# First attention of a two-layer kernel: one of eight heads is ranked by pairwise comparisons on TensorE and ScalarE

### What is the reference?

```python
scores = jnp.einsum('bhqd,bhkd->bhqk', qh, kh)
probs = jax.nn.softmax(scores, axis=-1)
rank = jnp.argsort(jnp.argsort(-attention_weight, axis=-1), axis=-1)
top_mask = (rank < TOP_K).astype(probs.dtype)          # TOP_K = 32
probs = probs * top_mask
probs = probs / (jnp.sum(probs, axis=-1, keepdims=True) + RENORM_EPS)
out = jnp.einsum('bhqk,bhkd->bhqd', probs, vh)
...
out = (out - mu) * jax.lax.rsqrt(var + LN_EPS) * gamma + beta
```

### Which lines change?

From the fifth tile on, head 7 is no longer ranked on VectorE. Its weights are loaded apart (`awp`), and split by POOL and PE into three bf16 parts (`high(a)`, `high(r)`, `low`), transposed so that keys lie on the partitions. A matrix `differ` of +1 and -1 gives, for one unit, 128 differences of pairs of keys for 4 tiles (512 tokens) on PE; ACT takes the Sign of them with a small bias that breaks ties; a matrix `gather` sums the signs of each key in PSUM. Sixteen units give all pairs of a group of four tiles, so three groups make 48 units. They are spread over the iterations 2 to 12, in four slots of each. The sum's sign says whether a key is one of the 32, and it is transposed back to `winner`.

The order of the loops changes also: x is transposed two tiles ahead, ACT does the exponentials at the head of its iteration, DVE takes the maximum of the next tile's scores at the end of its own, the scores use one PSUM bank instead of two, and so do the products with V. That frees banks 3, 4 and part of 7. Some other evictions move to bank 5, and some semaphores are merged.

```diff
+    HD = 7
+    RANKED = ((4, 8), (8, 12), (12, 16))
+    RK0, NU_R = RANKED[0][0], 16
+    UNITS_AT = {2: (1, 2, 1, 2), 3: (1, 2, 1, 2), 4: (1, 2, 1, 0), 5: (1, 1, 1, 1), 6: (1, 1, 1, 1), 7: (1, 1, 1, 2),
+                8: (1, 1, 1, 0), 9: (1, 1, 1, 1), 10: (1, 1, 1, 1), 11: (1, 1, 1, 2), 12: (1, 1, 1, 0)}
+    WL_AT = [4, 8, 12]
+    TT_AT = {2: 8, 3: 10, 6: 12, 7: 14}
...
 # DVE
+            def half_heads(t, half):
+                n = H0 if t < RK0 else HD
+                return range(-(-n // 2)) if half == 0 else range(-(-n // 2), n)
...
-                for h in range(half * HALF, (half + 1) * HALF):
+                for h in half_heads(t, half):
                     last = V.max(top8[:, r % 2, h], src[:, h * S2:(h + 1) * S2])
...
-            for t in range(3):
+            for t in range(4):
                 norm0_stats(t)
...
+                if it == 0:
+                    score_max(0)
                 if top:
-                    score_max(it)
                     top_replace(it, 1, 1)
...
                     output_stats(it - 1)
+                if it + 1 < NT:
+                    score_max(it + 1)
                 if top:
                     top_replace(it, 3, 1)
...
 # POOL
+                    pool.wait_ge(rank_ready, DONE[f"l{g}"])
+                    nc.gpsimd.tensor_scalar(p0[:, u, HD * S2:], winner[:, g % 2, t - RANKED[g][0]], 0.0, None, ALU.is_gt)
+                    link(nc.gpsimd.tensor_scalar(p0[:, u, 0:HD * S2], w0[:, u, 0:HD * S2], LOWEST, None, ALU.is_equal))
+            def remainders(t0, t1):
...
+                link(nc.gpsimd.tensor_tensor(r, a, high(a), ALU.subtract))
+                nc.gpsimd.tensor_tensor(low[:, i:i + t1 - t0], r, high(r), ALU.subtract).then_inc(rem_ready, 1)
...
 # PE
+            def rank_step(n):
+                if n >= 2:
+                    pe.wait_ge(signed, n - 1)
+                if n < len(UNIT_SLOTS):
...
+                    matmul(PS[3 + n % 2][:], differ[:, j], terms[:, g % 2, 0], stop=False)
+                    matmul(PS[3 + n % 2][:], differ[rows, j], terms[rows, g % 2, 1], start=False).then_inc(differed, 1)
+                if n >= 2:
...
+                    last = matmul(PS[7][0:S2], gather[:, j], signs[:, (n - 2) % 4], start=(j == 0), stop=(j == NU_R - 1))
...
+            x_transpose(0)
             queries0(0)
+            x_transpose(1)
+            differences()
             for it in range(NT + 1):
                 if it + 1 < NT:
                     queries0(it + 1)
+                rank_steps(it, 0)
                 t = it - 1
...
                     last.then_inc(p0_tr, 1)
+                if it + 2 < NT:
+                    x_transpose(it + 2)
+                if it in TT_AT:
+                    pe.wait_ge(xT_ready, it + 3)
+                    pe.wait_ge(rem_ready, 2 + sorted(TT_AT).index(it))
+                    for i in range(2):
+                        last = terms_transpose(TT_AT[it] + i,
+                                               PS[6][:].bitcast(BF16)[:, 512 + i * 2 * P:512 + (i + 1) * 2 * P])
+                    last.then_inc(rank_tr, 1)
...
+                rank_steps(it, 1)
...
+                rank_steps(it, 2)
+                rank_steps(it, 3)
+                if it in WL_AT:
+                    pe.wait_ge(xT_ready, it + 3)
+                    winner_transpose(WL_AT.index(it))
...
 # ACT
+            def sign_units(it, slot):
+                for n, at in enumerate(UNIT_SLOTS):
+                    if at == (it, slot):
+                        act.wait_ge(differed, n + 1)
+                        nc.scalar.activation(signs[:, n % 4], PS[3 + n % 2][:], ACT.Sign,
+                                             bias=tie[:, n % NU_R:n % NU_R + 1]).then_inc(signed, 1)
             for it in range(NT + 4):
+                if it < NT:
+                    u = it % 2
+                    act.wait_ge(nmax0, it + 1)
...
+                if it == 0:
+                    for q in range(2):
+                        act.wait_ge(rank_tr, DONE[f"d{q}"])
+                        nc.scalar.activation(differ[:, 8 * q:8 * (q + 1)].rearrange("p j n -> p (j n)"), PD[:],
+                                             ACT.Copy).then_inc(rank_ready, 1)
+                    act.wait_ge(rank_tr, DONE["s"])
+                    nc.scalar.activation(gather.rearrange("p j k -> p (j k)"), PS[7][:].bitcast(BF16),
+                                         ACT.Copy).then_inc(rank_ready, 1)
...
+                sign_units(it, 0)
...
+                if it + 2 < NT:
+                    evac_x(it + 2)
...
+                sign_units(it, 1)
...
+                sign_units(it, 2)
...
+                sign_units(it, 3)
```

More of the change, by code:

```diff
@@ L19 @@
 MASKED = -1e30
+TINY = 1.1754943508222875e-38
 ROUND = 12582912.0
@@ L61, in flamingo_kernel @@
     NXT, NY = 5, 3
+    HD = 7
[3 more added lines that the diff above has]
+                8: (1, 1, 1, 0), 9: (1, 1, 1, 1), 10: (1, 1, 1, 1), 11: (1, 1, 1, 2), 12: (1, 1, 1, 0)}
+    UNIT_SLOTS = [(it, s) for it in UNITS_AT for s in range(4) for _ in range(UNITS_AT[it][s])]
+    WL_AT = [4, 8, 12]
+    TT_AT = {2: 8, 3: 10, 6: 12, 7: 14}
+    EVENTS = ["d0", "d1", "s", "t0", 8, 10, "w0", "l0", 12, 14, "w1", "l1", "w2", "l2"]
+    RANK_GROUP = {t: g for g, (t0, t1) in enumerate(RANKED) for t in range(t0, t1)}
+    EVAC_IT = {t: it for it, t in TT_AT.items()} | {f"l{g}": it for g, it in enumerate(WL_AT)}
+    DONE = {name: i + 1 for i, name in enumerate(EVENTS)}
+    assert len(UNIT_SLOTS) == NU_R * len(RANKED)
     KEEP_X, KEEP_H, KEEP_E = (7, 8), (12, 20), 40
@@ L84, in sem @@
             return stack.enter_context(nc.semaphore(name))
-        PS = [stack.enter_context(nc.psum_tensor(f"bank{i}", [P, 512], F32)) for i in range(8)]
+        PS = [stack.enter_context(nc.psum_tensor(f"bank{i}", [P, 512], F32)) for i in range(3)]
+        PD = stack.enter_context(nc.psum_tensor("bank34", [P, 1024], F32))
+        PS += [PD[:, 0:512], PD[:, 512:1024]]
+        PS += [stack.enter_context(nc.psum_tensor(f"bank{i}", [P, 512], F32)) for i in range(5, 8)]
         X = sb("X", [P, NT, D])
@@ L241, in flamingo_kernel @@
         ld_aw = [sem(f"ld_aw{i}") for i in range(3)]
+        ld_awp = [sem(f"ld_awp{i}") for i in range(2)]
+        rem_ready = sem("rem_ready")
+        rank_tr = sem("rank_tr")
+        rank_ready = sem("rank_ready")
+        differed = sem("differed")
+        signed = sem("signed")
         ld_wattn = sem("ld_wattn")
@@ L508, in _ @@
             rstd(0, 2, 3, 1e-5, rs0_ready)
+            rstd(0, 3, 4, 1e-5, rs0_ready)
             pool.wait_ge(ld_ctxd, 16 * 4)
@@ L528, in _ @@
                     keep_top(it - 1)
+                if it == 1:
+                    remainders(*RANKED[0])
                 t = it - 2
@@ L698, in queries0 @@
                     pe.wait_ge(xT_ready, t)
+                held = [e for e in EVAC_IT if EVAC_IT[e] < t - 2]
+                if held:
+                    pe.wait_ge(rank_ready, max(DONE[e] for e in held))
                 for c in range(DC):
@@ L701, in queries0 @@
                 last.then_inc(x_tr, 1)
+            def queries0(t):
+                u, b = t % 2, t // TB
                 pe.wait_ge(xT_ready, t + 1)
@@ L710, in queries0, with differences @@
                 last.then_inc(scores0, 1)
+            def differences():
+                pe.wait_ge(consts, 2)
+                for q in range(2):
+                    if q == 1:
+                        pe.wait_ge(rank_ready, DONE["d0"])
+                    for b in range(2):
+                        d0 = (2 * q + b) * 8
+                        matmul(PS[3 + b][:].rearrange("p (d k) -> p d k", k=S2), band[0:S2],
+                               band[0:S2, 0:S2].unsqueeze(1).to_broadcast([S2, 8, S2]), stop=False)
+                        for d in range(8):
+                            last = matmul(PS[3 + b][:, d * S2:(d + 1) * S2], nband[0:S2],
+                                          band[0:S2, d0 + d + 1:d0 + d + 1 + S2], start=False,
+                                          stop=(d == 7 and d0 + 8 < S2 // 2))
+                        if d0 + 8 == S2 // 2:
+                            twice = PS[3 + b][:, 8 * S2 - S2 // 2:8 * S2]
+                            matmul(twice, nband[0:S2], band[0:S2, S2 // 2:S2], start=False, stop=False)
+                            last = matmul(twice, band[0:S2], band[0:S2, S2:S2 + S2 // 2], start=False)
+                    last.then_inc(rank_tr, 1)
+                pe.wait_ge(rank_ready, DONE["d1"])
+                for j in range(NU_R):
+                    last = nc.tensor.transpose(PS[7][:].bitcast(BF16)[:, j * S2:(j + 1) * S2], differ[0:S2, j],
+                                               ident_b[0:S2, 0:S2])
+                last.then_inc(rank_tr, 1)
@@ new lines, in terms_transpose @@
+            def terms_transpose(t, bank):
+                a, r, i = awp[:, t - RK0:t - RK0 + 1], rem[:, (t - RK0) % 4:(t - RK0) % 4 + 1], (t - RK0) % 4
```

(109 more changed lines are left out.)

194 lines of the change are left out of this document (121 added, 73 removed).

### Where does the old version spend its time?

The page is one execution under the profiler, slowest core; times in us unless marked ns, Lnnn a source line. Parts: engine busy times, 40 slices in busy tenths (PEclk is TensorE's granted clock), DMA queues, the critical chain, the costliest instruction groups (busy, mean ns, idle before and its releaser), DMA issues.

```text
span 617.4 us, 11685 instructions
## 1 busy us (share of the span) xinstructions
PE 421.8 (68%) x2862; PEld 327.1 (53%) x2865; DVE 484.7 (79%) x2474; ACT 322.6 (52%) x879; POOL 362.7 (59%) x642
## 2 busy tenths in 40 slices
PE   4334475444455347979799798753999999999900
PEld 2222353332334223335688686531699999999900
DVE  6999999999999945996799999976056655666626
ACT  4333554444433538983467555412367777777600
POOL 6766677666886542626533245557367777777630
PEclk9965565555555559996899998865999999999955
DMA  8940011000000000000893000000223222222139
GB/s 219 242 118 17 19 27 26 18 18 18 18 18 2 1 0 2 1 0 2 279 367 150 18 19 19 19 20 10 45 47 75 74 73 75 69 70 70 60 112 323
DMA packets 52627, 42.54 MB, mean 69 GB/s; under 512 B 29288, under 2 KB 47376, under 8 KB 52176
## 3 DMA queue, kind: packets, MB, share of 16 engines
q1 hardware_dynamic: 45664, 29.40, 16.4%
q0 software_dynamic: 4768, 10.28, 5.3%
q10 hardware_dynamic: 2128, 2.10, 1.1%
HBM read 32.07 MB, written 9.70 MB: 68 GB/s over the span
## 4 chain that ended last, share of the span: by engine, by line
DVE 27%; POOL 10%; issue 9%; PE 7%; ACT 4%; DMA 3%; DVEq 3%; SPq 0%; POOLq 0%; ACTq 0%
PE bank L679 6%; POOL rsx L664 4%; DVE oT L1743 3%; DVE wT L1818 3%; POOL slot_table L641 3%; DVE o_t L1807 3%; DVE nmax L1623 2%; DVE st L1831 2%; DVEq L1805 2%; DMA WR<-result 2%; ACT R L1190 2%; DVE EPB L1626 1%; DVE tmp L1826 1%; POOL rsx L663 1%; DVE mvx L1832 1%
## 5 line engine op out<-in xcount | busy, mean ns | idle before, releaser
L679 PE MATMUL bank<-K,xT 128*128 128x256 f32 x64 | 32.2, 657 | 69.1 <-ACT xT L1066 69.1
L679 PEld LDWEIGHTS bank<-xT,EPB 128*128 128x128 f32 x624 | 75.6, 192 | 3.5 <-issue 1.5
L679 PE MATMUL bank<-xT,EPB 128*128 128x128 f32 x624 | 76.1, 275 | 1.1 <-ACT xT L1279 1.1
L1356 DVE MATCH_REPLACE8 EPB<-top,EPB 128x64 f32<-128x64 f32 x384 | 75.3, 204 | 0.0
L679 PE MATMUL bank<-R,K 128*128 x312 | 73.6, 379 | 0.0
L476 POOL TENSOR_SCALAR rs<-mv 128x1 f32<-128x1 f32 (+1 forms) x68 | 15.4, 226 | 89.3 <-DVE mv L1397 38.6
L679 PEld LDWEIGHTS bank<-K,xT 128*128 128x128 f32 x64 | 18.3, 315 | 77.9 <-ACT xT L1066 75.2
L679 PEld LDWEIGHTS bank<-R,K 128*128 128x128 f32 x312 | 56.3, 190 | 6.1
L1339 DVE MAX8 top<-EPB 128x8 f32<-128x64 f32 x384 | 54.3, 204 | 0.0
L1818 DVE SCALAR_TENSOR_TENSOR wT<-tmp,mvx,R 128x256 f32<-128x256 f32 x39 | 19.7, 505 | 43.7 <-POOL rsx L664 43.7
L672 POOL DMA_INDIRECT wT<-tokens,tab x39 | 41.5, 1064 | 15.9 <-DMA tab<-slot_table 8.5
(11 more groups left out here) (254 smaller groups left out, 1260.4 us busy)
## 6 DMA issues: line engine op xcount, KB each, us to landing
WR<-in_fside_Bx8xSxS_dram SPq DMA_DIRECT2D x16, 256.0 KB, 3.0
WR<-in_L_ffn_w_dram SPq DMA_DIRECT2D x2, 2048.0 KB, 12.3
R<-in_L_ffn_w_dram SPq DMA_DIRECT2D x2, 2048.0 KB, 21.6
X<-in_x_dram SPq DMA_DIRECT2D x4, 512.0 KB, 5.4
tokens<-XN SPq DMA_DIRECT2D x16, 128.0 KB, 1.7
WR<-result SPq DMA_DIRECT2D x3, 512.0 KB, 8.3
WR<-result ACTq DMA_DIRECT2D x3, 512.0 KB, 9.0
out_dram<-X SPq DMA_DIRECT2D x3, 512.0 KB, 7.1
```

Of the source, the lines that this page charges most:

```text
L679: return nc.tensor.matmul(out, lhsT, rhs, start=start, stop=stop)
L1356: last = V.match_replace(w0[:, t % 2, h * S2:(h + 1) * S2], top8[:, r % 2, h], src[:, h * S2:(h + 1) * S2], LOWEST)
```

### How fast was the old version?

| | before |
|---|---|
| device time, median of 3 | 620.76 us (620.38 to 621.88) |
| the profiled execution, its time / its span | 619.32 us / 617.4 us |
| DVE busy | 484.7 us (79%) |
| PE busy | 421.8 us (68%) |
| POOL busy | 362.7 us (59%) |
| ACT busy | 322.6 us (52%) |
| mean granted clock of PE | 0.778 |

### What was expected?

The prediction took VectorE to bound the kernel where the change acts: 15.8 us saved less 7 us given back in stalls and at the start, some 9 us gained, so 612 us, with a range of 604 to 621.

### Did it help?

New time over old: 1.029, so slower.

The kernel became slower: 638.58 us (median of 4, 634.76 to 641.68) against 620.57 us before (median of 4, 619.26 to 621.88). The ratio is 1.029, with a 95% interval of 1.023 to 1.035. The profiled execution took 638.84 us, its span 636.6 us. Two kernels of the experiments, the one that doesn't wait for the winners and the one with a unit moved, had one run each, the profiled one, in a slower state of the chip: their medians include it, their ratios leave it out.

What follows compares the result with a forecast made beforehand.

Steps and rivals of the forecast that it cites:

- VectorE's saving: Ranking on VectorE: a head no longer needing four MAX8 and MATCH_REPLACE8 rounds saves 1.3 us, twelve heads 15.8 us.
- the 2.1 us of slack of the product with V: A tile's V product ended at 135.4 and the denominator used it at 137.54; about 1.6 us of that goes.
- The price of a unit: Each of 48 units: one 128x512 Sign on ScalarE, 0.60 us, and three 512-column bf16 products on TensorE, 1.3 to 1.7 us.
- I expect TensorE to hold: Usual four-unit iteration: TensorE rises to about 12 us, as long as the new 12.1 us tile; granted clock should rise.
- The chain of a usual tile: Four iterations put transposes of the weights' parts ahead of the V product: about 1 us stall each, 3 to 4 in all.
- The start: Difference matrices built over TensorE and ScalarE ahead of the second tile's scores cost about 3 us more.
- The rival of the prediction: Clock stays 0.50, TensorE with waits bounds eleven iterations at over 14 us each, 630 us; slower by over 0.3%: 0.14.

### Why was the prediction wrong?

I forecast 612 us, faster with 77%, and the kernel took 638.58 us. The main cause of the measured outcome: the comparison itself, whose work lies mostly on TensorE and ScalarE, costs 26.2 us (638.58 us with it, 612.36 us with the same order, seven ranked heads and no comparison), while the lighter VectorE brings 7.4 us (619.81 us with eight ranked heads in the new order, 612.36 us with seven). The new order itself costs nothing (ratio 1.000 to the kernel before).

Point by point:

- *VectorE's saving, forecast 15.8 us.* Its size was off and its use even more so. With seven heads and no comparison VectorE was busy for 199.9 us up to the last `den`, with eight for 213.3 us, so its work shrank by 13.4 us, 1.1 us in each of twelve tiles and not 1.3. The last `den` came only 9.0 us earlier (214.83 and 223.84 us), because VectorE's idle time grew by 4.4 us, 3.8 us of it in the wait for X (3.3 to 7.1 us). The medians of the two kernels differ by 7.4 us; their profiled executions differ by 9.7 us, as that of the kernel with eight heads was 2.1 us above its median, so 7.4 and 9.0 us can't be set against each other. The prediction counted the 2.1 us of slack of the product with V and not that of POOL's chain, which was closer. In the kernel before:

```profile
132.09 1.20 DVE L1449 TENSOR_REDUCE vfac<-mask_b 128x16 f32<-128x1024 bf16 x1
132.37 0.72 POOL L535 TENSOR_TENSOR X<-X,o_t 128x256 f32<-128x256 f32 x1
...
135.10 0.40 DVE L1401 BATCH_NORM_STATS2 st<-X 128x6 f32<-128x256 f32 x1
```

 X was complete at 133.1 us and its statistics began at 135.1 us, 2.0 us later. But the mask reduction of 1.20 us ahead of them is in this tile alone, so in the others about 0.8 us is left, less than the saving of 1.1 us.

- *The price of a unit, forecast as 1.3 to 1.7 us of TensorE and 0.60 us of ScalarE.* The products' price held: 512 columns took 515 to 545 ns in the mean, three of them 1.6 us. That is a mean over both clocks; three took 1.71 us in a stretch at a granted clock of 0.50 (from 86.96 us), the clock that the forecast was made for and its upper end, and 1.03 us in one at 1.00 (from 111.09 us). The Sign took 693 ns, not the 600 of the eviction that I took it from. The Sign reads its bias from a tile, the eviction does not. The Trainium skill, "ScalarE: Activation LUTs", section "What ACT_TABLE_LOAD costs", gives (N + 335)/1.2 ns for an activation with such a bias, 706 ns by that formula as an estimate for 512 columns; the trace's 693 ns agrees. These group rows are of the changed kernel, 40 to 200 us, and no table was loaded around a Sign: both kernels have four loads.

```profile
L1264 ACT ACTIVATE R<-bank,R 128x512 bf16<-128x512 f32 x47 | 31.9, 693 | 0.7 <-PE bank L756 0.7
L756 PE MATMUL bank<-R 128*64 128x512 bf16 x47 | 25.6, 545 | 0.0
L756 PE MATMUL bank<-R 64*128 64x512 bf16 x46 | 23.7, 515 | 2.2 <-issue 1.0 <-ACT R L1264 0.9
L756 PE MATMUL bank<-R 128*128 128x512 bf16 x39 | 20.5, 525 | 20.7 <-ACT R L1264 20.6
```

- *"I expect TensorE to hold", since with its 5 to 7 us of units it would be busy for about 12 us of a tile, and ScalarE for about 9.* This is the step that failed: the overlap, not the sums. The prediction had a tile of 12.1 us. In the eleven steps that hold units, TensorE was busy for 123.77 us, 11.3 us a step, and ScalarE for 99.08 us, 9.0 us a step, much as forecast. But a step took 15.1 us (166.17 us for eleven). Without the comparison the same eleven took 12.9 us each (141.78 us). The two rows are of the changed kernel and of the one with seven heads and no comparison (after the length PE, PEld, DVE, ACT, POOL, then PEclk, DMA share, GB/s):

```profile
33.33:199.50 166.17, 123.77 (x461) 59.40 (x465) 141.31 (x1090) 99.08 (x312) 107.55 (x200) 0.71 0.10 24
28.68:170.46 141.78, 67.24 (x273) 51.66 (x272) 138.91 (x1089) 67.22 (x256) 102.37 (x185) 0.55 0.12 30
```

 The clock did rise, but only to a mean of 0.70 (both from 40 to 100 and from 100 to 200 us, against 0.53 and 0.50 before). 0.70 is a mix in time of the two levels, 1.2 and 2.4 GHz: from 104 to 108 us the granted clock was 0.50, from 110 to 118 us it was 1.00, from 120 to 124 us 0.50 again. Nine products in a row from 132.27 us ran at 0.53 us each, the three from 111.09 us at 0.34. The Trainium skill, "TensorE: Matmul & The Clock Gate", Part 1, says that the throttled state is the default and that activity releases it; that the clock rose together with PE's busy time (49.8 to 76.3 of 100 us) agrees with it.

 What the prediction left out is what stands between the pieces of work: it set a busy sum against the length of a tile. A unit is a round trip: product on TensorE, Sign on ScalarE, gather on TensorE, with two PSUM banks between them, in two programs that run strictly in their written order and have the exponentials, evictions and quantisations of the stage between the steps. In the last of the group rows above TensorE idled 20.7 us ahead of a unit's first product, 20.6 of it until a Sign. Not all of this is loss: with units of an eighth of the columns it still idled 17.9 us there, and the kernel took 623.62 us. The timeline of the fifth tile's stall shows a stop that did cost time:

```profile
82.30 0.60 ACT L1324 ACTIVATE wT<-bank 128x512 f32<-128x512 f32 x1 [2.20 <-PE bank L918]
82.80 3.04 ACT L1331 ACTIVATE R<-R,sc,isgu 128x256 f32<-128x256 f32 x6
...
85.74 0.59 ACT L1230 ACTIVATE xn_t<-X,nb,rs 128x256 f32<-128x256 f32 x1
86.23 0.67 ACT L1264 ACTIVATE R<-bank,R 128x512 bf16<-128x512 f32 x1
...
86.96 1.71 PE L756 MATMUL bank<-R 128*128 128x512 bf16 x3 [4.69 <-ACT R L1264]
...
88.70 0.59 ACT L1373 ACTIVATE R<-bank 64x512 bf16<-64x512 f32 x1 [1.31 <-PE bank L756]
...
90.12 0.31 ACT L1275 ACTIVATE EPB<-bank,nmax 128x64 f32<-128x64 f32 x1
```

 The Sign at 86.23 stood behind a transpose's eviction that waited for PE, six quantisations (3.04 us) and a normalisation; TensorE stood still for 4.69 us until it; ScalarE then waited 1.31 us for the sums; and the exponentials of the next tile, which stand behind the winners' eviction, began only at 90.12 us, 7.1 us after their maximum was ready (82.35 + 0.68). The next tile's chain starts from them.

- *The chain of a usual tile.* I expected four iterations with 1 us of stall. It was eleven of sixteen tiles with up to 2.7 us. One of them, in the changed kernel's timeline:

```profile
132.27 4.77 PE L756 MATMUL bank<-R 128*128 128x512 bf16 x9 [1.97 <-ACT R L1264]
...
135.60 1.26 POOL L589 TENSOR_TENSOR EPB<-EPB 128x512 f32<-128x512 f32 x1
...
136.97 2.08 PE L756 MATMUL bank<-K,xT 128*128 128x256 f32 x4
...
138.84 1.29 PE L756 MATMUL bank<-R 128*128 128x512 bf16 x3
...
140.06 0.66 PE L880 MATMUL bank<-ident,EPB 128*128 128x128 f32 x4
...
140.75 0.60 ACT L1305 ACTIVATE EPB<-bank 128x512 f32<-128x512 f32 x1 [3.40 <-PE bank L880]
...
141.40 1.11 PE L756 MATMUL bank<-V,EPB 128*128 128x66 f32 x8 [0.47 <-ACT EPB L1305]
...
142.54 0.16 DVE L1601 SCALAR_TENSOR_TENSOR den<-ssum,bank 128x8 f32<-128x8 f32 x1 [1.20 <-PE bank L756]
```

 POOL had p0 complete at 136.86 us, and TensorE took it up at 140.06, 3.2 us later: it worked off nine products of the iteration before (4.77 us), then the scores (2.08), then one more unit. In the kernel before TensorE stood waiting for p0 at this point:

```profile
131.66 0.72 PEld L724 LDWEIGHTS bank<-ident,EPB 128*128 128x128 f32 x4 [0.69 <-POOL EPB L524]
```

 It is tempting to move the one unit that stands right ahead, but with that unit moved behind the product with V the kernel took 637.86 us. VectorE then waited less for the product with V (9.3 us in all and not 16.9) and more for POOL's X (19.9 and not 10.3), so that place alone is not the cause.

- *The start, forecast 3 us.* It was too small by 1 to 2 us: the first `den` began at 28.68 us without the comparison (seven heads) and at 33.33 us with it. The difference matrices are copied out by ScalarE between TensorE's steps ahead of the second tile's scores; VectorE waited 4.5 us for these:

```profile
16.63 1.06 ACT L1284 ACTIVATE R<-bank 128x1024 bf16<-128x1024 f32 x1
...
17.75 1.94 PE L756 MATMUL bank<-R 64*128 64x512 bf16 x20 [4.50 <-ACT R L1284]
...
19.72 1.02 ACT L1284 ACTIVATE R<-bank 128x1024 bf16<-128x1024 f32 x1 [2.03 <-PE bank L756]
20.80 1.03 PE L818 MATMUL bank<-ident_b,R 64*128 64x64 bf16 x16 [1.12 <-ACT R L1284]
...
21.76 2.07 PE L756 MATMUL bank<-K,xT 128*128 128x256 f32 x4
...
23.87 0.69 DVE L1591 TENSOR_REDUCE nmax<-bank 128x8 f32<-128x512 f32 x1 [4.48 <-PE bank L756]
```

 Without the comparison that maximum began at 18.91 us (seven heads) and without any wait.

- *The rival of the prediction* (the clock stays at 0.50, TensorE with its waits becomes the bound at over 14 us in each of eleven iterations, 630 us) had the right side and nearly the right step (15.1 us), and was 9 us short. Its condition did not hold: the clock rose to 0.70, and TensorE was busy for 74% of the eleven steps, so it was not bound by its work alone.

Of the 26.2 us, three parts are measured by kernels: cutting the products to an eighth of their columns gave back 10.4 us (628.14 us), cutting the Signs too gave back 4.5 us more (623.62 us), and 11.3 us stayed with the small units, the start and the stops. Each part is uncertain by about 1 us, as the kernels ran on different chips. How much of the first two is the columns' own time and how much the stops that they lengthen is not separated. The split of the last part is read from profiles alone, and by the times of `den`, where it is 13.3 us at the sixteenth, 2 us of which come back later: 4.1 us are there at the first `den` (28.68 without the comparison, 32.76 with narrow units), 5.9 us come up to the fifth, where six or four units per iteration meet the weights' transposes and quantisations, and 3.3 us in the eleven others. Which of the small evictions and waits make the last two was not isolated. The wait for the result is no part: with the mask from a constant and all work kept the kernel took 638.58 us. How many of the 26.2 us a granted clock of 1.00 throughout would have given back is open too; no run holds the clock. Not tried was the seven-head ranking in the old order, and units spread so that none stands behind the quantisations.

### What carries over to other kernels?

Before work is moved from the bounding engine to two idle ones, don't set its busy time against their idle share: if it goes back and forth between them, count each crossing, and read what stands ahead of each step in both in-order programs. First run the kernel with the saving and none of the new work: it (here 612.36 us) shows what may be won at most, and here that was half of the 15.8 us counted for the removed instructions, in part because the next chain, GpSimd's, was less than a tile's saving away. A wait that stands out in a trace (5.4 us for the first winners) need not be a cause: taking it away moved nothing.

### What did the runs show of the hardware?

- The same kernel's spread grew with the comparison: 634.76 to 641.68 us over 4 runs, against 617.59 to 621.29 us over 13 runs of the kernel before. The fastest run had a mean granted clock of 0.855, the slowest of 0.804. The kernel before kept within 3.7 us while its clock ran from 0.771 to 0.828. That looks as if the time went with TensorE's clock now, but the kernel with one unit moved does not bear it out: 636.16 us at 0.820 and 643.83 us at 0.839. The cause of the spread is open.
- With products of 64 columns the granted clock was 0.50 (40 to 100 us) and 0.55 (100 to 200 us), with 512 columns 0.70 in both. With the Signs cut to 64 columns too it was 0.69 and 0.55, though TensorE was busy for almost the same time from 40 to 100 us (39.97 us with the long Signs, 39.19 us with the short ones). So the mean clock of a stretch did not follow from the busy sum alone. A product of 64 columns took 229 to 257 ns in the mean against 515 to 545 ns for 512 at the higher mean clock, so an eighth of the columns left nearly half of the time.
- A Sign of 64 columns took 317 ns, one of 512 columns 693 ns. A line through these two gives, as an estimate, 0.84 ns per column and some 263 ns for the instruction, so 48 of them would cost ScalarE 12.6 us before the first column.
